# Attention layers of a graph network: weighing four chunks at once, one-hots from broadcast lane rows, shorter row scans

## What was changed

- VectorE weighs the four chunks of a group in one operation (128 x 1024) in place of four (128 x 256); TensorE and the gathers wait for whole groups.
- The transposed one-hot is made by ScalarE from a row of lanes that a DMA broadcasts to all partitions, in place of TensorE transposes and a copy from PSUM. The rows are written to DRAM once while the edge orders are loaded.
- `is_lane` has four groups of buffers in place of eight, and is made in `work_out` for the block being worked out, in place of two groups ahead in `come_in`.
- In layer 1 the sums rotate over three PSUM banks in place of two.
- In the scans on one partition, the ends are read from PSUM where the transposes leave them, the carries are copied by ScalarE, the row for the factor is a row of `is_lane`, and the difference to the new top takes a subtraction and a fused minimum and product.

```diff
+                sp.wait_ge(s_lane_h, 2)
+                sp.dma_start(k.lane_rows_a[0:NC * P].rearrange("(q p e) -> p q e", q=CQ, e=P), lane_h[:, :, :])\
+                    .then_inc(s_lane_out, 16)
+                sp.dma_start(k.lane_rows_a[NC * P:].rearrange("(o e) -> o e", o=1), no_lane[:, :]).then_inc(s_lane_out, 16)
+                sp.wait_ge(s_lane_out, 32)
...
+                nc.vector.memset(no_lane[:, :], -1.0).then_inc(s_lane_h, 1)
+                nc.vector.tensor_copy(lane_h[:, :, :], lane_f[:, :, :]).then_inc(s_lane_h, 1)
...
-    BANKS = 2 if dots else 4
+    BANKS = 3 if dots else 4
+    BANK = ((0, 1, 2, 0), (1, 2, 0, 1)) if dots else ((0, 1, 2, 3), (0, 1, 2, 3))
+    BACK = ((2, 2, 3, 3), (3, 3, 3, 3)) if dots else ((4, 4, 4, 4), (4, 4, 4, 4))
...
-        is_lane_b = new("is_lane_b", [P, 2, G, P], BF16)
-        is_lane = sb("is_lane", [P, RING, G, P])
+        lane_row = new("lane_row", [P, 2, G * P], BF16)
+        is_lane = sb("is_lane", [P, SG, G, P])
...
+            @block.sync
+            def _(sp):
+                def groups(i, first):
+                    for u in range(2):
+                        g = 2 * i + u
+                        if not first:
+                            sp.wait_ge(s_near, g - 1)
+                            sp.sem_inc(s_sp_go, 1)
+                        sp.dma_start(lane_row[:, u, :], k.lane_rows_a[at(g * G * P, G * P)].partition_broadcast(P))\
+                            .then_inc(s_row[u], 16)
+                rounds(sp, NS * SG // 2, groups)
...
-                            pool.wait_ge(s_values, G * (g - RING + 1))
+                            pool.wait_ge(s_values, g - RING + 1)
...
-                def lanes(g, c, n):
-
-                    if n >= RING:
-                        act.wait_ge(s_sums, G * (g - RING + 1))
+                def lanes(g, q, begin):
+
+                    if not begin:
+                        act.wait_ge(s_sums, G * (g - SG + 1))
                     for j in range(G):
-                        ins = nc.scalar.activation(is_lane[:, c, j, :], k.lane[:, :], ACT.Abs,
+                        ins = nc.scalar.activation(is_lane[:, q, j, :], k.lane[:, :], ACT.Abs,
                                                    bias=k.lane_a[:, at(g * G + j, 1)], scale=-1.0)
                     ins.then_inc(s_abs, 1)
                     act.wait_ge(s_abs, g + 1)
-                    if n >= 2:
-                        act.wait_ge(s_turned, g - 1)
-                    nc.scalar.activation(is_lane_b[:, c % 2, :, :], is_lane[:, c, :, :], ACT.Relu, bias=1.0,
-                                         scale=-1.0).then_inc(s_lane_b, 1)
-                    act.wait_ge(s_lane_b, g + 1)
-                    nc.scalar.activation(is_lane[:, c, :, :], is_lane[:, c, :, :], ACT.Relu, bias=1.0,
+                    nc.scalar.activation(is_lane[:, q, :, :], is_lane[:, q, :, :], ACT.Relu, bias=1.0,
                                          scale=-1.0).then_inc(s_lane, 1)
 
-                def columns(g, u, n):
-                    act.wait_ge(s_turned, g + 1)
+                def turned_lanes(g, u, loaded, n):
+
+                    act.wait_ge(s_row[u], 16 * loaded)
                     if n >= 2:
                         act.wait_ge(s_rows, g - 1)
-                    nc.scalar.copy(lane_is[:, u, :, :], ps_turn[:, u, :, :]).then_inc(s_cols, 1)
+                    lanes_of = lane_is[:, u, :, :].rearrange("p j e -> p (j e)")
+                    nc.scalar.activation(lanes_of, lane_row[:, u, :], ACT.Abs, bias=k.own_lane[:, 0:1],
+                                         scale=-1.0).then_inc(s_near, 1)
+                    act.wait_ge(s_near, g + 1)
+                    nc.scalar.activation(lanes_of, lanes_of, ACT.Relu, bias=1.0, scale=-1.0).then_inc(s_cols, 1)
...
-                            columns(g + 1, (c + 1) % 2, n + 1)
+                        if not (last and q >= SG - 2):
+                            turned_lanes(g + 2, c % 2, SG * a + (c + 2) // 2 + 1, n + 2)
...
-                        if not (last and q >= SG - 2):
-                            lanes(g + 2, (c + 2) % RING, n + 2)
-                        if q:
+                        else:
...
+                        act.wait_ge(s_passed, s + 1)
+                        if not (first and v == 0):
+                            act.wait_ge(s_carry, s)
+                        nc.scalar.copy(carries[:, 1, :, :], pass_back[:, :, 1:])
+                        nc.scalar.copy(carries[:, 0, :, :], pass_on[:, :, 0:SB]).then_inc(s_carries, 1)
...
+                    if q in (SG + 1, 1, 2, 3):
+                        lanes(RING * a + SG * v + q % (SG + 1), q % (SG + 1), first and v == 0)
...
-                def turn(g, u, n):
-
-                    pe.wait_ge(s_lane_b, g + 1)
-                    if n >= 1:
-                        pe.wait_ge(s_cols, g)
-                    for j in range(G):
-                        ins = nc.tensor.transpose(ps_turn[:, u, j, :], is_lane_b[:, u, j, :], k.ident_b[:, :])
-                    ins.then_inc(s_turned, 1)
...
+                    pe.wait_ge(s_values, g + 1)
                     for j in chunks:
                         n = G * g + j
-                        pe.wait_ge(s_values, n + 1)
                         if not (begin and c * G + j < BANKS):
-                            pe.wait_ge(s_added, n - BANKS + 1)
-                        nc.tensor.matmul(ps_sums[:, j % BANKS, 0:sum_w], is_lane[:, c % RING, j, :],
+                            pe.wait_ge(s_added, n - BACK[c % 2][j] + 1)
+                        nc.tensor.matmul(ps_sums[:, BANK[c % 2][j], 0:sum_w], is_lane[:, c % SG, j, :],
                                          values[:, c % 2, j, :], start=True, stop=True).then_inc(s_sums, 1)
...
-                        nc.tensor.transpose(ps_ends[:, 0:P], line[:, 0:1], k.ident[:, :])
-                        nc.tensor.transpose(ps_ends[:, P:2 * P], line[:, P - 1:P], k.ident[:, :]).then_inc(s_ends, 1)
+                        nc.tensor.transpose(back[:, :, 0:SB], line[:, 0:1], k.ident[:, :])
+                        nc.tensor.transpose(ahead[:, :, 1:], line[:, P - 1:P], k.ident[:, :]).then_inc(s_ends, 1)
...
-                        nc.tensor.matmul(ps_carried[:, 2:2 + H], on_lane[:, :], less[:, :], start=True, stop=True)
+                        pe.wait_ge(s_lane, RING * a + c + 1)
+                        pe.wait_ge(s_carries, s + 1)
+                        nc.tensor.matmul(ps_carried[:, 2:2 + H], is_lane[0:1, 0, 0, :], less[:, :], start=True, stop=True)
...
-                def weigh(a, v, q, j, begin):
-                    n = G * (RING * a + SG * v + q) + j
+                    nc.vector.tensor_tensor(to, to, ps_sums[:, BANK[c % 2][j], 0:sum_w], ALU.add).then_inc(s_added, 1)
+
+                def weigh(a, v, q, begin):
+                    g = RING * a + SG * v + q
                     if not (begin and q < 2):
-                        dve.wait_ge(s_sums, n - 2 * G + 1)
+                        dve.wait_ge(s_sums, G * (g - 1))
                     nc.vector.tensor_tensor(
-                        values[:, q % 2, j, 0:D].rearrange("p (h c) -> p h c", h=H),
-                        gathered[:, SG * v + q, j, 0:D].rearrange("p (h c) -> p h c", h=H),
-                        scores[:, v, q * G + j, :].unsqueeze(2).to_broadcast([P, H, C]),
+                        values[:, q % 2, :, 0:D].rearrange("p j (h c) -> p j h c", h=H),
+                        gathered[:, SG * v + q, :, 0:D].rearrange("p j (h c) -> p j h c", h=H),
+                        scores[:, v, q * G:(q + 1) * G, :].unsqueeze(3).to_broadcast([P, G, H, C]),
                         ALU.mult).then_inc(s_values, 1)
...
+                        dve.wait_ge(s_passes, s + 1)
                         if not (first and v == 0):
                             nc.vector.tensor_copy(ahead[:, :, 0:1], pass_on[:, :, SB:SB + 1])
-                        nc.vector.tensor_copy(back[:, :, 0:SB], ps_ends[:, 0:P].rearrange("p (h b) -> p h b", h=H))
-                        chain(nc.vector.tensor_copy(ahead[:, :, 1:], ps_ends[:, P:2 * P].rearrange("p (h b) -> p h b", h=H)))
-                        dve.wait_ge(s_passes, s + 1)
-                        scan(in_row(pass_on), in_row(passes), in_row(ahead), -BIG, there)
+                            dve.wait_ge(s_carries, s)
                         chain(scan(in_row(pass_back), in_row(passes_back), in_row(back), -BIG, from_end))
-                        nc.vector.tensor_copy(carries[:, 0, :, :], pass_on[:, :, 0:SB])
-                        nc.vector.tensor_copy(carries[:, 1, :, :], pass_back[:, :, 1:])
-
-                        nc.vector.tensor_scalar(on_lane[:, :], k.lane[0:1, :], k.lane_a[0:1, at(s * SB, 1)],
-                                                k.goes_on[:, at(s, 1)], ALU.is_equal, ALU.mult)
-                        chain(nc.vector.tensor_tensor(new_top[:, :], ahead[:, :, 0], pass_back[:, :, 0], ALU.max))
```

(91 more changed lines are left out.)

## What the kernel has to compute

```python
    # layer 1
    qe = q[:, c, :]
    ke = k[:, r, :]
    ve = v[:, r, :]
    sim = jnp.einsum('hed,hed->eh', qe, ke) * scale
    m = jax.ops.segment_max(sim, c, num_segments=bs)
    p = jnp.exp(sim - m[c])
    s = jax.ops.segment_sum(p, c, num_segments=bs)
    attn = p / s[c]
    out_e = attn.T[..., None] * ve
    out_e = out_e.transpose(1, 0, 2).reshape(-1, NHEAD * HDIM)
    agg = jax.ops.segment_sum(out_e, c, num_segments=bs)
    return agg @ Wo.T + bo
...
    # layer 2, with self-loops added
    logits = jax.nn.leaky_relu(a_src[src] + a_dst[dst], NEG_SLOPE)
    seg_max = jax.ops.segment_max(logits, dst, num_segments=n)
    ex = jnp.exp(logits - seg_max[dst])
    denom = jax.ops.segment_sum(ex, dst, num_segments=n)
    alpha = ex / denom[dst]
    msgs = xl[src] * alpha[:, :, None]
    out = jax.ops.segment_sum(msgs, dst, num_segments=n).reshape(n, H * C) + bias
```

## Where the time went without the edit

| | before |
|---|---|
| median of 3 runs | 4560.5 us (4559.86 to 4561.88) |
| profiled execution, own time | 4562.13 us |
| its span in the profile | 4560.4 us |
| PE (TensorE matmul) busy | 2680.6 us (59%) |
| DVE (VectorE) busy | 2901.1 us (64%) |
| ACT (ScalarE) busy | 1895.8 us (42%) |
| POOL (GpSimd) busy | 2243.2 us (49%) |
| DMA, 97 GB/s over the span | 441.07 MB |
| granted TensorE clock | 0.863 |

### Its profile

How to read it: one execution, slowest core, us unless ns; L and a number is a source line. 1 busy time by engine, 2 the same in 40 slices (tenths; PEclk the granted TensorE clock), 3 DMA queues, 4 the chain that set the end, 5 groups by cost and what they waited for, 6 DMA issues and landing times. The chain is left out here.

```text
span 4560.4 us, 63821 instructions
## 1 busy us (share of the span) xinstructions
PE 2680.6 (59%) x9945; PEld 1660.1 (36%) x9991; DVE 2901.1 (64%) x6714; ACT 1895.8 (42%) x5472; POOL 2243.2 (49%) x2227
## 2 busy tenths in 40 slices
PE   0000000255556767667766467777618999999798
PEld 0000000133334445555554334444403444444365
DVE  7700000455556478888887768888876888888545
ACT  0122222133332244445441266666412777777421
POOL 1877776377773155445541066666400555555200
PEclk9999999977778888788887767777759999999899
DMA  4011115433332354445442133333313666666600
GB/s 125 6 7 7 7 7 15 95 103 105 103 103 47 124 151 140 131 134 147 134 128 63 49 97 89 90 94 89 64 51 113 174 176 177 176 176 175 170 0 28
DMA packets 309416, 441.07 MB, mean 97 GB/s; under 512 B 159807, under 2 KB 214908, under 8 KB 309221
## 3 DMA queue, kind: packets, MB, share of 16 engines
q0 software_dynamic: 127648, 356.11, 29.1%
q1 hardware_dynamic: 177068, 76.58, 7.6%
q10 hardware_dynamic: 4640, 7.73, 0.5%
HBM read 396.97 MB, written 43.11 MB: 97 GB/s over the span
## 5 line engine op out<-in xcount | busy, mean ns | idle before, releaser
L1095 POOL DMA_INDIRECT l_gathered<-value_key_table,l_idx x448 | 432.9, 966 | 556.8 <-DVE x_nodes L1366 280.9
L1095 POOL DMA_INDIRECT l_gathered<-xl_table,l_idx x448 | 437.1, 976 | 422.4 <-ACT l_idx L1103 201.8
L1821 POOL DMA_INDIRECT x_nodes<-dst_table,m_idx x440 | 416.6, 947 | 460.8 <-PE m_ps_sums L1923 176.6
L375 POOL DMA_INDIRECT rec_b<-row_b,at_b x425 | 527.4, 1241 | 230.1 <-ACT row_b L364 125.2
L957 POOL DMA_INDIRECT l_gathered<-h_table,l_idx x440 | 417.2, 948 | 225.3 <-issue 110.2
L1534 PE MATMUL l_ps_sums<-l_values,l_is_lane 128*128 128x257 f32 x880 | 321.1, 528 | 326.6 <-ACT l_values L1510 326.6
L1923 PE MATMUL m_ps_sums<-x_nodes 128*128 128x512 f32 x880 | 467.3, 613 | 9.6 <-ACT x_nodes L1852 4.1
L1360 DVE TENSOR_TENSOR sums<-sums,l_ps_sums 128x264 f32 (+1 forms) x896 | 383.1, 428 | 103.3 <-PE l_ps_sums L1243 68.1
L1243 PE MATMUL l_ps_sums<-l_values,l_is_lane 128*128 128x272 f32 x896 | 353.9, 531 | 117.6 <-DVE l_values L1366 92.2
L1910 PE MATMUL m_ps_hidden<-src_parts,m_lane_is 128*128 x880 | 418.0, 557 | 5.1 <-issue 3.8
L1243 PE MATMUL l_ps_sums<-x_nodes 128*128 128x264 f32 x896 | 321.8, 475 | 158.4 <-DVE x_nodes L1366 104.3
(11 more groups left out here) (325 smaller groups left out, 5939.7 us busy)
## 6 DMA issues: line engine op xcount, KB each, us to landing
m_lane_row<-lane_rows SPq DMA_DIRECT2D x88, 160.0 KB, 3.9
l_gathered<-value_key_table,l_idx POOLq DMA_INDIRECT x448, 3.7
l_gathered<-xl_table,l_idx POOLq DMA_INDIRECT x448, 2.8
l_gathered<-h_table,l_idx POOLq DMA_INDIRECT x440, 2.7
x_nodes<-dst_table,m_idx POOLq DMA_INDIRECT x440, 3.9
rec_b<-row_b,at_b POOLq DMA_INDIRECT x425, 2.6
value_key_table<-p_slots SPq DMA_DIRECT2D x26, 256.0 KB, 2.0
x_nodes<-x_table SPq DMA_DIRECT2D x2, 3328.0 KB, 12.0
```

What stands on the lines that cost most here:

```text
L375: pool.indirect_dma_start(k.rec_b, bass.IndirectOffsetOnAxis(at_b[:, j:j + 1], 0), row_b[:, j, :], None).then_inc(s_done[j], 16)
L1095: pool.indirect_dma_start(gathered[:, c, j, :], None, table, bass.IndirectOffsetOnAxis(idx[:, c, j:j + 1], 0))\
L1821: pool.indirect_dma_start(gathered[:, c, :], None, table, bass.IndirectOffsetOnAxis(idx[:, u, j:j + 1], 0))\
```

## A guess before measuring

The prediction took a loop of VectorE and TensorE waiting for each other, VectorE busiest, to bound both attention stages. It summed 4560.5 - 90 (layer 1) - 36 (layer 2) + 1 = 4435 us and predicted 4438 us, between 4385 and 4515.

## On the chip

The kernel now needs 1.2% more time.

| | before | after |
|---|---|---|
| median, runs side by side | 4561.2 us (4 runs) | 4620.0 us (4 runs, 4615.3 to 4627.4) |
| ratio, 95% interval | | 1.0125 (1.0105 to 1.0145) |
| VectorE busy (page) | 2901.1 us | 2814.0 us |
| TensorE busy (page) | 2680.6 us | 2594.7 us |

What follows compares the result with a forecast made beforehand.

Steps and rivals of the forecast that it cites:

- The sum: Whole kernel: layer 1 gains 3.2 us x 28 = 90 us, layer 2 1.3 us x 28 = 36 us, extra DMA costs 1 us.
- Weighing by fours: VectorE, weighing a group: one operation of 1.21 us replaces four of 0.354 us, gaining 0.2 us a group, 0.8 us a block.
- TensorE should feed it sooner: Layer 1, first weighing to next products: without 16 transposes a block and with a third bank, VectorE waits less, 1.5 us a block.
- Late one-hots: Layer 2: third group's `is_lane`, made only behind the wait for the second group's sums, has TensorE stand about 2.2 us.
- Row scans: VectorE's scans on one partition, 2.36 us a block: copies and on-lane row leave, 1.3 us left, 0.9 us gained after a 0.2 us wait.
- The bound: Both attention stages: VectorE and TensorE wait for each other; VectorE is busiest, 734 of 890 us and 546 of 692 us.
- The strongest rival of the prediction: Late one-hots 2.2 us, ScalarE's late carries 1.5 us a block, third bank gives nothing: about 4670 us; slower had chance 0.07.

## Looking back

### Why the prediction was wrong

The forecast was 4438 us (4385 to 4515), faster with a chance of 0.90; measured were 4620.0 us, slower by 1.25%. The loss has two main causes, and both are shown by undoing them. The kernel works in blocks of four groups, each of four chunks of edges. First, ScalarE makes the one-hots of a block's third group behind its own wait for the second group's sums, and TensorE stands for them. Second, VectorE weighs the four chunks of a group in one operation. With the first undone alone (one call moved) the kernel took 4586.7 us, ratio 1.0048; with the weighing chunk by chunk alone 4607.8 us, ratio 1.0091; with both 4561.2 us, ratio 0.9996, the time of before. The first is worth about 35 us, the second about 24 us once the first is undone.

The sum took 90 us off layer 1 and 36 us off layer 2; measured were 37.6 and 18.0 us more. Step by step:

- **Weighing by fours, 0.8 us a block gained: step failed.** The prediction counted VectorE's saving, 0.354 us four times against 1.21 us once. The sizes held (1.22 us), the sign of its worth did not. The adds of finished sums and the first sums of the next group wait for a piece of 1.2 us: TensorE idled 4.62 us before a block's first sums in place of 3.80 us, and then VectorE waited for the sums. With this part alone put into the kernel before, it took 4679.8 us, 116 us more, 89.2 us of it in layer 1. The changed kernel, which also has a third bank and no transposes, lost less; which of the two softens the loss was not tried.
- **"TensorE should feed it sooner", 1.5 us a block in layer 1: step failed.** The view of waits bounded this term: before the change VectorE waited for sums 17.9 us in 13 blocks, 1.4 us a block. After it, that wait was 48.4 us, 3.7 us a block. The stretch from the scaling of the table to the fourth products, in which most sums are made, grew from 9.74 to 10.44 us in layer 1. The transposes are gone, but TensorE had to wait for whole groups and for the one-hots. With both causes undone the wait was 10.7 us in 14 blocks, 0.8 us a block, so about half of the 1.4 us was to be had.
- **Late one-hots: mechanism named, put at nothing in layer 1.** The prediction had TensorE stand 2.2 us a block, charged it to layer 2 alone, and left all 3.2 us of gains in layer 1. TensorE did stand 2.23 us a block in layer 1, and moving the making ahead of the wait took layer 1 from 872.0 to 839.2 us (1.2 us a block). In layer 2, where the prediction charged it, TensorE's wait for one-hots fell from 76.0 to 13.3 us and the time stayed (671.5 and 672.6 us).
- **Row scans, 0.9 us a block gained: size nearly right, worth not.** From the copy of the top to the next add VectorE took 1.68 us (2024.44 to 2026.12) in place of 2.36 us. Layer 2 kept it (6.14 to 5.52 us for the stretch). In layer 1 the stretch grew from 6.28 to 6.56 us. TensorE, idle 2.04 us and then at the lower of its two clocks (1.2 GHz, granted 0.50), took 3.78 us for four rows, and VectorE waited 2.40 us for the transpose behind them. From 1700 to 2400 us these four rows took 3.0 us before and 3.7 us after in the mean, and VectorE's wait behind them rose from 18.0 to 31.2 us in 13 blocks, 1.0 us a block; it stayed so with both causes undone.
- **The bound.** Busy shares were read as "VectorE is the busiest", so that less work there would count. With the one-hots moved ahead, VectorE is busy 24.2 us of a block of 30.84 us in layer 1 (549.00 / 700 x 30.84), against 26.0 of 30.74 us before (591.67 / 700 x 30.74): 1.8 us less work and no time gained. What it saved it waited for TensorE.
- **What was left of the gains.** With both causes undone, layer 1 took 24.7 us less than before. The two terms that then remain, 0.9 and 1.5 us a block, had been put at 67 us. So the sum was too large there even without the two causes.

The strongest rival of the prediction had the way right: the late one-hots and ScalarE's late carries on the loop, 4670 us, in its chance of 0.07 for slower. It did not have the weighing among its causes. In the changed kernel TensorE's wait for the carries was small, 11.5 us in about 24 blocks of layer 2.

The clock follows these waits more than it leads them. Granted clock in layer 1 was 0.82 before and 0.75 after; with 16 products a block put in to fill TensorE's time it was 0.79 and the time 4626.6 us, not better. The Trainium skill (TensorE: Matmul & The Clock Gate, Part 1: The HAM clock gate) has TensorE at half its clock after idling, and the trace agrees: the clock is 0.50 in the sums that follow 4.62 us of idling.

Open: layer 2 of the changed kernel. Its 18 us are not split. Moving the one-hots moved nothing there, and weighing chunk by chunk again brought loads of code (50 pieces of 8 KB in 500 us, with a wait of VectorE of about 3 us in each second block) that hide what it is worth. The broadcast rows and the third bank were not tried by themselves.

### What to carry to other kernels

When two engines hand work to and fro in a fixed order, the size of a piece sets how long the other stands: fusing four small operations into one saved 0.2 us of VectorE's time per group and cost 116 us on its own, because neither sums nor emptied banks came out in between. In an in-order queue, look for ready work that stands behind a wait for another engine; moving one such call was worth 35 us here. Move no more than that: with all one-hots made ahead, ScalarE's carries came late, and the kernel took 56 us more. Price a saving on the busiest engine only after the waits on both sides of it have been followed in the timeline; the engine's own wait is the most that faster feeding can give back.

### What the runs showed of the hardware

- With the weighing chunk by chunk in the changed kernel, the loop of layer 2 loaded code on each turn: with the one-hots ahead as well, 50 pieces of 8 KB in 500 us, five a turn, and once a turn VectorE stood 2.7 to 3.6 us while a piece came in, which the profile puts down to "issue". The kernel before, with more VectorE instructions in the same stretch (1344 against 1178), loaded none.
- A sum of 264 columns (two instructions of TensorE) came every 0.88 us at the granted clock of 0.50, four rows took 3.78 us there, and 1.89 us at 1.00.
